# A transposed copy of the node table in SBUF, read column by column by VectorE and ScalarE

### What does this kernel compute?

```python
h = relu(layernorm(x))                                   # 6250 x 256
W = einsum('rb,bio->rio', comp, basis)
msgs = einsum('ni,rio->nro', h, W)[src, edge_type]
agg = segment_sum(msgs, dst)
z = gelu(agg + h @ loop_w + h_bias + h)
out = x + layernorm(z) * ln_gamma + ln_beta
```

### Which lines change?

From superstep 3 to 23, three tiles are no longer gathered by GpSimd: SyncE's tile moves from group 10 to group 7, ScalarE takes one of group 8 and VectorE one of group 10. For the two new ones, h is kept transposed in SBUF (`hT`, 128 features x 2 halves x 6250 nodes). It is built in superstep 2: SyncE loads 49 blocks of 128 rows through three staging buffers, TensorE turns them, ScalarE copies them into `hT`. Then in each superstep SyncE lists the tile's 128 indices, the engine loads them into registers, 32 at a time, and copies one column of two elements per partition for each edge into `gT`; TensorE turns `gT`, and VectorE copies the result into `gath`. To make room, `gath` shrinks from eleven groups to nine (groups 9 and 10 use the buffers of groups 3 and 4), and `hT` shares memory with the buffers of the first stage. In supersteps 1 and 2 GpSimd gathers all 66 tiles.

```diff
-    SP_TILE = (SG - 1, GT - 1)
+    COL0 = 3
+    BUILD = COL0 - 1
+    SP_TILE = (7, GT - 1)
+    DVE_TILES = ((10, GT - 1),)
+    ACT_TILE = (8, GT - 1)
+    COL_TILES = (ACT_TILE, DVE_TILES[0])
...
+    GS = 9
+    BACK = 6
+    BLOCKS = -(-N // P)
+    BATCH = 10
...
-        gath = sb("gath", [P, SG, GT, D])
+        gath = sb("gath", [P, GS, GT, D])
...
             def fetch_rows(s):
 
-                hold(sp, s_rnow, s * 16)
-                hold(sp, s_agg, s * SG)
+                hold(sp, s_rnow, (s - COL0) * 16 + 16)
...
+            def load_blocks():
+                for k in range(BLOCKS):
+                    if k >= 3:
+                        sp.wait_ge(s_hTp, k - 2)
+                    rows = block_rows(k)
+                    sp.dma_start(stage_h[k % 3][0:rows, :], h_table[k * P:k * P + rows, :]).then_inc(s_hld[k % 3], 16)
...
+                with sp.Fori(COL0, S_LAST) as s:
+                    for q, rows in PAIR:
+                        sp_load_nt(sp, q, s * STEP - STEP + q * P, rows)
+                    hold(sp, s_agg, s * SG)
+                    list_columns(s)
+                    list_rows(s)
                     fetch_rows(s)
...
             def superstep(s, groups):
                 for j in range(groups):
-                    hold(pool, s_agg, (s - 1) * SG + j + 1)
+                    if j >= GS:
+                        hold(pool, s_agg, s * SG + (j - BACK + 1))
+                    elif j + BACK in range(GS, SG) and not (isinstance(s, int) and s == 1):
+                        hold(pool, s_agg, (s - 1) * SG + (j + BACK + 1))
+                    else:
+                        hold(pool, s_agg, (s - 1) * SG + (j + 1))
...
+            def turn_blocks(blocks):
+
+                for k in blocks:
+                    rows = block_rows(k)
+                    pe.wait_ge(s_hld[k % 3], 16 * (k // 3 + 1))
+                    if k >= 2:
+                        pe.wait_ge(s_hTe, k - 1)
+                    for half in range(HALVES):
+                        last = nc.tensor.transpose(block_bank(k)[:, half * P:half * P + rows],
+                                                   stage_h[k % 3][0:rows, half * P:(half + 1) * P], ident[0:rows, 0:rows])
+                    last.then_inc(s_hTp, 1)
...
+            def turn_columns(s, i):
...
+                for half in range(HALVES):
+                    at = COL_HALF[i] * D + half * P
+                    last = nc.tensor.transpose(p_out[REST][:, at:at + P], gT[COL_BUF[i]][:, half, :], ident[:, :])
+                last.then_inc(s_tp, 1)
...
+            def keep_blocks():
+
+                for k in range(BLOCKS):
+                    rows = block_rows(k)
+                    act.wait_ge(s_hTp, k + 1)
+                    nc.scalar.copy(hT[:, :, k * P:k * P + rows],
+                                   block_bank(k)[:, 0:D].rearrange("p (h r) -> p h r", h=HALVES)[:, :, 0:rows]
+                                   ).then_inc(s_hTe, 1)
+
+            def copy_columns(s):
+
+                hold(act, s_colsa, (s - COL0) * 16 + 16)
+                for e0 in range(0, P, LOADS):
+                    _, at = nc.values_load_multi_w_load_instructions(
+                        col_act[0:1, e0:e0 + LOADS], engines=[mybir.EngineType.Activation], min_val=0, max_val=N - 1,
+                        skip_runtime_bounds_check_because="the copy that uses it checks its own bounds")
+                    for i in range(LOADS):
+                        last = nc.scalar.copy(gT[2][:, :, e0 + i:e0 + i + 1], hT[:, :, bass.ds(at[i], 1)])
+                    last.then_inc(s_cola, 1)
+
             def superstep(s, after):
 
+                if isinstance(s, int) and s == BUILD:
+                    keep_blocks()
+                if with_columns(s):
+                    copy_columns(s)
                 for j in range(GT):
...
+            def copy_columns(s, n):
+
+                if n == 0:
+                    hold(dve, s_colsd, (s - COL0) * 16 + 16)
+                i, e0 = n // CHUNKS, n % CHUNKS * LOADS
+                _, at = nc.values_load_multi_w_load_instructions(
+                    col_dve[0:1, n * LOADS:(n + 1) * LOADS], engines=[mybir.EngineType.DVE], min_val=0, max_val=N - 1,
+                    skip_runtime_bounds_check_because="the copy that uses it checks its own bounds")
+                for c in range(LOADS):
+                    last = nc.vector.tensor_tensor(gT[i][:, :, e0 + c:e0 + c + 1], hT[:, :, bass.ds(at[c], 1)],
+                                                   w_ones.unsqueeze(2), ALU.mult)
+                last.then_inc(s_cold, 1)
...
+                    if with_columns(s) and j in range(0, 2 * CHUNKS, 2):
+                        copy_columns(s, j // 2)
```

More of the change, by code:

```diff
@@ L61, in build_rgcn @@
     assert SETTLED_LAST == 1 and LAST_G > 3
-    SP_TILE = (SG - 1, GT - 1)
+    COL0 = 3
[4 more added lines that the diff above has]
+    COL_TILES = (ACT_TILE, DVE_TILES[0])
+    COL_BUF = (2, 0)
+    COL_HALF = (1, 0)
+    OFF_POOL = (SP_TILE, ACT_TILE) + DVE_TILES
     ROW_B = 4 * D
     LOADS = 32
-    assert LAST_G < SG
+    CHUNKS = P // LOADS
+    GS = 9
+    BACK = 6
+    BLOCKS = -(-N // P)
+    BATCH = 10
+    assert LAST_G < SG and COL0 < S_LAST - 1 and GS + 2 == SG
     EB = -(-NT // P)
@@ L101, in build_rgcn @@
         below = sb("below", [P, P])
-        iota_i = sb("iota_i", [P, (S_LAST + 1) * SG], I32)
+        NW = (S_LAST + 1) * SG
+        early = sb("early", [P, 5 * NW])
+        iota_i = early[:, 0:NW].bitcast(I32)
         iota_win = sb("iota_win", [P, WIN])
@@ L106, in build_rgcn @@
         waste = sb("waste", [P, 1])
-        step_base = sb("step_base", [P, (S_LAST + 1) * SG])
-        least = sb("least", [P, S_LAST + 1, SG])
+        step_base = early[:, NW:2 * NW]
+        least = early[:, 2 * NW:3 * NW].rearrange("p (s j) -> p s j", j=SG)
         basis_sb = sb("basis_sb", [P, NB, HALVES, D])
@@ L129, in build_rgcn @@
         dloc = sb("dloc", [P, NG, GT])
-        room = sb("room", [P, NG])
-        offs = sb("offs", [P, NG])
+        room = early[:, 3 * NW:3 * NW + NG]
+        offs = early[:, 4 * NW:4 * NW + NG]
         offs_i = sb("offs_i", [1, NG], I32)
@@ L135, in build_rgcn @@
         flag_i = sb("flag_i", [1, 1], I32)
-        xc = [sb(f"xc{i}", [P, CR, D]) for i in range(XS)]
+        hT_mem = sb("hT", [P, HALVES * N])
+        hT = hT_mem[:, :].rearrange("p (h n) -> p h n", n=N)
+        xc = [hT_mem[:, i * CR * D:(i + 1) * CR * D].rearrange("p (r d) -> p r d", d=D) for i in range(XS)]
+        late = XS * CR * D
+        gath_late = hT_mem[:, late:late + (SG - GS) * GT * D].rearrange("p (j t d) -> p j t d", t=GT, d=D)
+        assert late + (SG - GS) * GT * D <= HALVES * N
+        gT = [early[:, i * D:(i + 1) * D].rearrange("p (h e) -> p h e", h=HALVES) for i in range(3)]
+        stage_h = [early[:, i * D:(i + 1) * D] for i in range(3)]
+        at = 3 * D
+        col_dve = early[0:1, at:at + 2 * P].bitcast(I32)
+        at += 2 * P
+        col_act = early[0:1, at:at + P].bitcast(I32)
+        assert at + P <= 5 * NW
         xr = sb("xr", [REST_N, D])
@@ L196, in build_rgcn @@
         agg_nt = [gath[:, 5 + q, 0:NB, :].rearrange("p t d -> p (t d)") for q in SLOTS]
-        aggT_nt = [gath[:, 8 + q, 0:NB, :].rearrange("p t d -> p (t d)") for q in SLOTS]
+        aggT_nt = [hT_mem[:, q * DB:(q + 1) * DB] for q in SLOTS]
         p_sum = [ps(f"p_sum{i}", [P, 512]) for i in range(MS)]
@@ L213, in build_rgcn @@
         w_comp = p_wide[:, at:at + NR * NB].rearrange("p (b r) -> p b r", r=NR)
-        assert 2 * D <= 512 and at + NR * NB <= 1024
+        at += NR * NB
+        w_ones = p_wide[:, at:at + HALVES]
+        assert 2 * D <= 512 and at + HALVES <= 1024
         s_const = sem("s_const")
@@ L246, in build_rgcn @@
         s_row = sem("s_row")
+        s_hld = [sem(f"s_hld{i}") for i in range(3)]
+        s_hTp = sem("s_hTp")
+        s_hTe = sem("s_hTe")
+        s_cold = sem("s_cold")
+        s_cola = sem("s_cola")
+        s_colsd = sem("s_colsd")
+        s_colsa = sem("s_colsa")
+        s_tp = sem("s_tp")
+        s_ev = sem("s_ev")
         s_bn_g = sem("s_bn_g")
@@ L292, in tiles_in, with pool_tiles, gathered, with_columns @@
             return LAST_T if groups < SG and j == groups - 1 else GT
[L294 to L302, removed]
+        def pool_tiles(s, j):
+            if isinstance(s, int) and s == S_LAST:
+                return tiles_in(LAST_G, j) if j < LAST_G else 0
+            if isinstance(s, int) and s < COL0:
+                return GT
+            return GT - len([1 for jr, _ in OFF_POOL if j == jr])
+        def gathered(s, j):
+            if isinstance(s, int):
+                return 16 * sum(pool_tiles(k, j) for k in range(s + 1))
+            upto = 16 * sum(pool_tiles(k, j) for k in range(COL0 + 1))
+            return (s - COL0) * (16 * pool_tiles(COL0, j)) + upto
+        def with_columns(s):
+            return not isinstance(s, int) or COL0 <= s < S_LAST
```

(126 more changed lines are left out.)

### Where does the old version spend its time?

How to read it: one execution, slowest core, us unless ns; L and a number is a source line. 1 busy time by engine, 2 the same in 40 slices (tenths; PEclk the granted TensorE clock), 3 DMA queues, 4 the chain that set the end, 5 groups by cost and what they waited for, 6 DMA issues and landing times.

```text
span 2007.9 us, 31481 instructions
## 1 busy us (share of the span) xinstructions
PE 1345.7 (67%) x7667; PEld 1233.2 (61%) x7667; DVE 854.9 (43%) x2485; ACT 348.1 (17%) x533; POOL 1505.7 (75%) x1611
## 2 busy tenths in 40 slices
PE   2377767766767677676675766757767667576677
PEld 1376656656666566665665666656656566566566
DVE  6875334344243343443524425334344253442433
ACT  5641111112011021111111201111111011020113
POOL 7777777777777777777777777777777777777775
PEclk9988878878788787787887878878778788787788
DMA  9634344343443443434434434344343443443433
GB/s 340 213 108 123 109 120 122 110 120 111 117 121 109 120 122 108 121 109 120 122 110 120 116 113 121 109 120 122 110 119 109 119 121 110 120 121 109 121 109 93
DMA packets 112699, 247.79 MB, mean 123 GB/s; under 512 B 31326, under 2 KB 59800, under 8 KB 112678
## 3 DMA queue, kind: packets, MB, share of 16 engines
q0 software_dynamic: 76256, 208.29, 36.0%
q1 hardware_dynamic: 35162, 32.87, 5.1%
q10 hardware_dynamic: 1260, 6.40, 0.8%
HBM read 234.62 MB, written 12.81 MB: 123 GB/s over the span
## 4 chain that ended last, share of the span: by engine, by line
POOL 62%; issue 22%; PE 8%; DMA 3%; DVE 2%; POOLq 1%; SPq 1%; ACT 1%; DVEq 0%; ACTq 0%
POOL gath L484 62%; PE p_sum L593 6%; DMA gath<-h_table,src_now 3%; PE p_out L546 1%; SPq L366 1%; DVE bn L870 0%; DVE bn_g L870 0%; POOLq L287 0%; DMA acc<-in_src 0%; PE p_out L539 0%; DVEq L1035 0%; DVE M L937 0%; POOLq L288 0%; PE p_out L537 0%; ACT xc L684 0%
## 5 line engine op out<-in xcount | busy, mean ns | idle before, releaser
L484 POOL DMA_INDIRECT gath<-h_table,src_now x1523 | 1440.0, 946 | 464.2 <-issue 454.7
L593 PE MATMUL p_sum<-M,gath 128*128 128x128 f32 x6448 | 1021.8, 332 | 543.9 <-DMA gath<-h_table,src_now 407.9
L593 PEld LDWEIGHTS p_sum<-M,gath 128*128 128x128 f32 x6448 | 982.8, 243 | 587.4 <-issue 343.1
L1029 DVE TENSOR_TENSOR acc<-acc,p_sum 128x256 f32 x269 | 113.1, 421 | 921.9 <-PE p_sum L593 919.0
L937 DVE TENSOR_TENSOR M<-here,p_wide 128x192 f32<-128x192 f32 x1076 | 309.0, 349 | 9.2
L546 PE MATMUL p_out<-basis_sb,acc 128*128 128x256 f32 (+1 forms) x784 | 205.9, 423 | 0.6 <-DVE acc L1029 0.6
L546 PEld LDWEIGHTS p_out<-basis_sb,acc 128*128 128x128 f32 (+1 forms) x784 | 172.1, 220 | 31.9 <-DVE acc L1029 0.8
L745 ACT CAST src_now<-srcT 128x36 int32 (+3 forms) x47 | 10.3, 219 | 819.7 <-DMA gath<-h_table,src_now 818.9
L926 DVE TENSOR_TENSOR here<-dloc,p_wide 128x192 f32<-128x192 f32 x269 | 93.6, 348 | 91.9 <-issue 91.9
L669 ACT ACTIVATE z_nt<-z_nt 128x256 f32<-128x256 f32 (+1 forms) x49 | 20.4, 417 | 462.8 <-DVE z_nt L836 462.8
L537 PE MATMUL p_out<-bias_sb,ones 1*128 1x256 f32 (+1 forms) x98 | 43.1, 527 | 79.6 <-ACT hT_nt L663 79.6
(11 more groups left out here) (96 smaller groups left out, 413.0 us busy)
## 6 DMA issues: line engine op xcount, KB each, us to landing
gath<-h_table SPq DMA_DIRECT2D x2944, 1.0 KB
gath<-h_table,src_now POOLq DMA_INDIRECT x1523, 2.8
xc<-in_x SPq DMA_DIRECT2D x8, 768.0 KB, 9.9
h_table<-xc ACTq DMA_DIRECT2D x8, 768.0 KB, 7.7
x_nt<-in_x SPq DMA_DIRECT2D x48, 128.0 KB
h_nt<-h_table SPq DMA_DIRECT2D x48, 128.0 KB
out<-y_nt SPq DMA_DIRECT2D x48, 128.0 KB, 2.0
gath<-in_x,src_now POOLq DMA_INDIRECT x66, 4.4
```

The source lines that it names most:

```text
L484: pool.indirect_dma_start(to, None, table, bass.IndirectOffsetOnAxis(ap=index, axis=0)).then_inc(semaphore, 16)
L593: last = nc.tensor.matmul(p_sum[j % MS][:, half * P:(half + 1) * P], gath[:, j, t, half * P:(half + 1) * P], M[:, j % MS, t, :, :].rearran ...
L1029: nc.vector.tensor_tensor(window, window, p_sum[j % MS][:, 0:KB * WIN].rearrange("p (c w) -> p c w", c=KB), ALU.add).then_inc(s_flush, 1)
```

### How fast was the old version?

| what | value |
|---|---|
| median of three runs | 2010.44 us |
| the profiled execution's own time | 2009.61 us |
| its span | 2007.9 us |
| GpSimd busy | 1505.7 us (75%) |
| TensorE matmuls busy | 1345.7 us (67%) |
| VectorE busy | 854.9 us (43%) |
| ScalarE busy | 348.1 us (17%) |
| chain that ended last: GpSimd / issue / TensorE | 62% / 22% / 8% |

### What was predicted before the run?

The prediction took GpSimd's issue of gathers as the bound: 40 fewer gathers at 1.245 us save 50 us, leaving 1961 us, and 7 us for building the table gives 1968 us, 1948 to 2040 eight times in ten.

### What happened to the run time?

New time over old: 1.061, so slower.

The changed kernel takes 2133.07 us (median of four runs, 2131.91 to 2134.08) against 2010.54 us (2009.86 to 2010.64) for the kernel before: a ratio of 1.061, 95% interval 1.0592 to 1.0628. It is slower by 122.5 us; 1968 us were forecast.

A forecast was written before the change was run, and what follows sets the result against it.

The forecast's parts named there:

- they arrive just in time: In each superstep, SyncE's 128 rows take 48 us as before; group 7 needs them after 47 gathers, 58 us in.
- The saving: GpSimd's gathers in supersteps 1 to 23: 40 fewer at 1.245 us each, 50 us, all on the chain of waits.
- The strongest way to the other side: ScalarE's register-addressed copies take 0.35 us, not 0.22: an 85 us loop, 21 times 3.7 us longer, about 2085 us; slower 0.23.
- The table's building: Superstep 2: 49 blocks at 1.1 us, about 54 us against 26 us of TensorE idle, mostly hidden; 7 us charged.
- the likeliest case: Whole kernel: 1968 us, within 1948 to 2040 us eight times in ten; faster than before 0.72.

### Why was the prediction wrong?

**The main cause.** The kernel is slower because the changed place of SyncE's tile closes a loop that is longer than a superstep's gathers. Before, SyncE's rows were needed in group 10, the last of the superstep; now in group 7, ahead of node tile 1. But SyncE, which works in order, stores node tile 1's output before it may start the next superstep's rows. So rows, group 7, node tile 1, its store and the next rows wait for each other in a ring of 85.4 us on average, and GpSimd, which needs 78.4 us for its 63 gathers, waits for buffers: 162.9 us in all, 18 of them while the table is built and most of the rest in the ring. With nothing moved but SyncE's tile, to group 8, and ScalarE's to group 7 in exchange, the kernel took 1976.25 us instead of 2133.07 us.

**The step that failed.** The prediction set SyncE's 48 us of rows against GpSimd's clock ("they arrive just in time", 58 us into the superstep) and stopped there. It counted an arrival, and not what the arrival releases, which sets when SyncE can start the next rows. In the kernel before, the rows began 12.4 us after a superstep's first gather (1062.24 and 1074.66 us), and 12.4 and 48.2 us are 60.6 us: even with that start kept there was no slack. In the changed kernel, from its fifth superstep on, they began 48 to 49 us after it, and TensorE waited 17 to 20 us for them each time. The ring as the trace of the changed kernel has it, from 987.78 to 1073.62 us, in us:

| from | to | us |
|---|---|---|
| first row issued | last row issued | 48.2 |
| last row issued | group 7 starts | 1.7 |
| group 7 starts | group 8 starts (group 7, node tile 1) | 10.0 |
| group 8 starts | output of node tile 1 ready | 14.7 |
| output ready | its store landed, SyncE goes on | 3.3 |
| four node loads, two column lists | row list issued | 3.2 |
| row list issued | first row issued | 4.7 |
| sum | | 85.8 |

With the tile in group 8 the third line drops out and 76 us are left. That kernel bears it out: while TensorE still waited for the rows they started 76.8 us apart on average, and then, with no such wait left, 78.4 us of gathers set the pace again. The prediction had the 48 us of the rows; what was missing was to draw the ring.

**The saving was right.** 40 gathers fewer at 1.245 us are 50 us. The rest of the account, by the traces: GpSimd's idle time beyond the gap after each gather went from 9.5 us to 162.9 us, 153 us more, and the time from its last gather to the end from 17 to 42 us, 25 us more (17 us again with the tile in group 8). Minus 50, plus 153, plus 25 is 128, where the span grew by 124; the gaps after the gathers are some 5 us shorter in all.

**The strongest way to the other side named the wrong engine.** It was that ScalarE would need 0.35 us a copy with an address from a register, 45 us in all ahead of the node tile, in a loop of 85 us that would take about 2085 us (its own terms make 2088). That the ring measured 85 us as well is chance: it is another loop, through SyncE. In the trace 32 copies took 3.12 to 3.37 us and the register loads between them 1.8 us, about 20 us for all 128. With 31 of 32 copies left out on both engines the kernel still took 2130.86 us; TensorE's wait for SyncE's rows only grew, from 18 to 29 us in a superstep.

**The table's building was sized too small.** 7 us were charged. Loading and turning the 49 blocks took SyncE 66.7 us, 1.36 us a block where 1.1 was estimated, and TensorE was held by it, so that GpSimd stood twice, 9.1 and 8.5 us, 18 us in all (SyncE's queue, then GpSimd, idle before in brackets):

```profile
183.29 66.72 SPq L508 DMA_DIRECT2D early<-h_table  x49
...
245.85 0.95 POOL L580 DMA_INDIRECT gath<-h_table,src_now  x1 [9.12 <-PE p_sum L699]
...
261.55 0.94 POOL L580 DMA_INDIRECT gath<-h_table,src_now  x1 [8.51 <-PE p_sum L699]
```

Where SyncE's tile was in group 8 those two stood at 7.8 and 7.9 us. That is about the 14 us by which that kernel missed 1962 us, the 2012.15 us of the kernel before beside it less 50 us of gathers; the likeliest case, 1968 us, was 8 us short of what it took.

**What the order of SyncE's issues is worth.** With the row list loaded ahead of the other loads the kernel took 2096.39 us, 37 us less, because SyncE's wait for that list of 512 bytes, 37.7 us in 21 supersteps, had lain in the ring. The Trainium skill, "DMA: Bandwidth & Descriptors", section "Anatomy of one DMA — SWDGE (gpsimd) path", fits about 2 us of fixed cost to a DMA on GpSimd's path. This load is on SyncE's, and from its issue to its release it took 1.92 us in one superstep and 2.55 us in the next: the same order, on another path.

### What carries over to other kernels?

When an engine that issues DMAs in order takes over work, write down the ring: what its data release, what that releases, and which of its own later waits depend on it. The ring's length is compared with the period of the engine that sets the pace, not with the time at which the data are first needed. Where a tile arrives by the queue that also stores a result, every step between the two lengthens the ring: moving the tile one group later, behind TensorE's part of node tile 1, was worth 157 us here.

### What did the runs show of the hardware?

Small copies with an address from a register run closer together than their recorded length. ScalarE's are listed at 190 ns each, but 32 of them took 3.12 us, so that they start 95 ns apart; VectorE's at 158 ns, and 32 took 3.81 us, 118 ns apart. The Trainium skill, "Perfetto Trace Analysis", section "Optimizing Scalar/DVE Operations", says that the recorded latency of an operation is about twice the time for which it keeps the engine; for ScalarE's copies the trace agrees, with 190 to 95 ns. For VectorE's the recorded time is four thirds of the spacing; whether the engine or the issue sets those 118 ns, no run here shows. Loading the next 32 addresses cost SyncE 2.0 to 2.1 us, ScalarE about 1.8 us.

TensorE's wait for the rows cost more than its own length. In the last 7.7 us of the 18 us in which it waited its granted clock was 0.50 (the 1.2 GHz level). Group 7's 24 matmuls then took 5.04 us at 0.56, and group 8's 24, after steady work, 2.84 us at 1.00 (2.4 GHz). By that difference some 2 us of the ring are an effect of the waiting in it; no run tested this alone.

```profile
core 0: us, PE busy (x) PEld busy (x) DVE busy (x) ACT busy (x) POOL busy (x), PEclk, DMA share, GB/s
1030.00:1037.70 7.70, 0.00 (x1) 0.01 (x1) 0.36 (x2) 0.00 (x0) 5.72 (x7) 0.50 0.39 106
1037.70:1042.74 5.04, 5.04 (x25) 4.92 (x25) 0.00 (x0) 0.00 (x0) 3.79 (x4) 0.56 0.46 133
1047.71:1050.55 2.84, 2.84 (x27) 2.84 (x26) 0.00 (x0) 0.00 (x0) 0.00 (x0) 1.00 0.16 46
```
